# Third layer norm made by VectorE, attended halves scaled together and added by TensorE, turns and router steps in another order

### What is the reference?

```python
x = x + attn(layernorm(x), qkv_w, qkv_b, out_w, out_b, decay_alpha)
x = x + xattn(layernorm(x), ctx_1024, W_qkv, W_proj, b_proj)
x = x + ffn(layernorm(x), router_w, router_b, expert_w)

def layernorm(x):
    return (x - mean(x)) / sqrt(var(x) + 1e-5)

def xattn(q, kv, ...):                       # per head
    attn = softmax(qh @ kh.T * 32 ** -0.5)
    return (attn @ vh) @ W_proj + b_proj

def ffn(t, ...):
    probs = softmax(t @ router_w.T + router_b)
    top_p, top_i = top_k(probs, 6)
    top_p = top_p / (sum(top_p) + EPS)
    gate = scatter(top_p, top_i)             # 16 gates a token, 10 of them zero
    acc = maximum(sum(gate), EPS)
    out = sum_e(t @ expert_w[e] * gate[:, e])
    return out / acc + EPS * sum(top_p)
```

### Which lines change?

The third norm's rows (x minus mean, times the inverse deviation) are made in one VectorE operation instead of a shift on VectorE and an Identity activation on ScalarE. The two attended halves are scaled in one VectorE operation over a view that takes both, and TensorE adds them by two accumulating products with the identity; GpSimd's addition and a wait of VectorE are gone. That turn stands in step 4 of the next group instead of 5, and its hi and lo copies at the head of step 5. In the router, scaling by the inverse sum and masking become one operation. The residual's turn of sequence 1 gets a point of its own, "tail7", one expert after the gates' turn.

```diff
-STD_AT, NORM_AT, TURN_AT, ROUTE_AT = (5, 2), (5, 3), (5, 4), (6, 0)
+TURN_STEP = 4
+NORM_AT, TURN_AT, ROUTE_AT = (5, 3), (5, 4), (6, 0)
...
-        ("tail5", [("R", 1)]), ("tail6", [("G", 1), ("I", 1)])):
+        ("tail5", [("R", 1)]), ("tail6", [("G", 1)]), ("tail7", [("I", 1)])):
...
-        att2 = ring("att2", 2, [T, HB, HD], F32)
-        av_hi, av_lo = at("av_hi", [T, HB, HD], F32), at("av_lo", [T, HB, HD], F32)
+        av = ring("av", 2, [T, 2, HB, HD], F32)
...
-                pool.wait_ge(nrm, 3 * u + 3)
-
-                need(pool, at_tr, u - 1)
-                pool.tensor_tensor(att2[u % 2][:], av_hi[:], av_lo[:], ALU.add).then_inc(att_rd, 1)
...
+                if (u, c) == NORM_AT:
+                    inverse_std(ln3, 0)
+                if c == TURN_STEP + 1 and u > 0:
+                    attended_again_hi(u - 1)
                 act.wait_ge(st_mm, n + 1)
...
-                if c == 5 and u > 0:
-                    attended_again_hi(u - 1)
...
-                if (u, c) == STD_AT:
-                    inverse_std(ln3, 0)
-                if (u, c) == NORM_AT:
-                    normalised(ln3, 0)
...
             inverse_std(ln3, 1)
-            normalised(ln3, 1)
...
+            def normalised_whole(st, b):
+                dve.wait_ge(st.rec, b + 1)
+                dve.tensor_scalar(xn[b][:], X[:, b, :], mv[:, b, 0:1], rstd[:, b:b + 1], ALU.subtract,
+                                  ALU.mult).then_inc(st.xn, 1)
...
-                need(dve, att_rd, u)
-                dve.reciprocal(rden[:].unsqueeze(2), pv[:, :, HD:HD + 1]).then_inc(nrm, 1)
-                dve.wait_ge(nrm, 3 * u + 1)
-                scale = rden[:].unsqueeze(2).to_broadcast([T, HB, HD])
-                dve.tensor_tensor(av_hi[:], pv[:, :, 0:HD], scale, ALU.mult).then_inc(nrm, 1)
-                dve.tensor_tensor(av_lo[:], pv[:, :, HD + 1:VW], scale, ALU.mult).then_inc(nrm, 1)
+                dve.reciprocal(rden[:].unsqueeze(2), pv[:, :, HD:HD + 1]).then_inc(inv, 1)
+                dve.wait_ge(inv, u + 1)
+
+                need(dve, at_tr, u - 1)
+                parts = bass.AP(pv.tensor, pv.offset, [list(pv.ap[0]), [VW, HB], [HD + 1, 2], [1, HD]])
+                dve.tensor_tensor(av[u % 2][:].rearrange("q i j d -> q j i d"), parts,
+                                  rden[:].unsqueeze(2).unsqueeze(2).to_broadcast([T, HB, 2, HD]),
+                                  ALU.mult).then_inc(att_rd, 1)
...
-                chain(dve.tensor_tensor(ex_b, ex_b, share(b, 1), ALU.mult))
-                chain(dve.tensor_tensor(ex_b, ex_b, mask[:, b, :], ALU.mult))
+                chain(dve.scalar_tensor_tensor(out=ex_b, in0=ex_b, scalar=gsum[:, b, 1:2], in1=mask[:, b, :], op0=ALU.mult,
+                                               op1=ALU.mult))
...
+                if c == TURN_STEP + 1 and u > 0:
+                    attended_again_lo(u - 1)
                 if c == PV_LAG and u > 0:
                     normalise(u - 1)
                 evacuate((u, c))
-                if c == 5 and u > 0:
-                    attended_again_lo(u - 1)
...
-                if (u, c) == STD_AT:
-                    scale_shift(ln3, 0)
+                if (u, c) == NORM_AT:
+                    normalised_whole(ln3, 0)
...
-            scale_shift(ln3, 1)
+            normalised_whole(ln3, 1)
...
             evacuate("tail6")
+            evacuate("tail7")
...
-                pe.transpose(psum[:, 6 + u % 2, 300:300 + T], att2[u % 2][:].rearrange("q j d -> q (j d)"),
-                             ident[0:T, 0:T]).then_inc(at_tr, 1)
+                for i in range(2):
+                    mm = pe.matmul(psum[:, 6 + u % 2, 300:300 + T], av[u % 2][:, i, :, :].rearrange("q j d -> q (j d)"),
+                                   ident[0:T, 0:T], start=(i == 0), stop=(i == 1))
+                mm.then_inc(at_tr, 1)
...
-                if c == 5 and u > 0:
+                if c == TURN_STEP and u > 0:
                     turn_attended(u - 1)
...
-                if e == 2:
-                    fill("tail6")
+                if e in (2, 3):
+                    fill(f"tail{e + 4}")
```

More of the change, by code:

```diff
@@ L299, in decoder_layer @@
         st_mm, p_exp, p_los, pv_mm = sem("st_mm"), sem("p_exp"), sem("p_los"), sem("pv_mm")
-        nrm, att_rd, at_tr, at_hi, at_lo = sem("nrm"), sem("att_rd"), sem("at_tr"), sem("at_hi"), sem("at_lo")
+        inv, att_rd, at_tr, at_hi, at_lo = sem("inv"), sem("att_rd"), sem("at_tr"), sem("at_hi"), sem("at_lo")
         lg_set, top_dve, lg_exp, x2e_set = (sem(n) for n in ("lg_set", "top_dve", "lg_exp", "x2e_set"))
@@ L306, in decoder_layer @@
         STACK_DMAS = 3
-        TOP_STEPS = 16
+        TOP_STEPS = 15
         def need(eng, s, v):
@@ L582, in _ @@
                 add_bias(ln2, b, pb_row)
-            def add_parts(u):
-                pool.wait_ge(nrm, 3 * u + 3)
-                need(pool, at_tr, u - 1)
-                pool.tensor_tensor(att2[u % 2][:], av_hi[:], av_lo[:], ALU.add).then_inc(att_rd, 1)
             for n in range(NSTEP):
@@ L596, in _ @@
                                    ALU.subtract).then_inc(p_los, 1)
-                if c == PV_LAG and u > 0:
-                    add_parts(u - 1)
                 for chunk in SPLIT_AT.get((u, c), []):
                     split(chunk)
-                if (u, c) == (NU - 1, NC - 1):
-                    add_parts(NU - 1)
             def add_expert(i, cols):
```

### Where does the old version spend its time?

How to read it: one execution, slowest core, us unless ns; L and a number is a source line. 1 busy time by engine, 2 the same in 40 slices (tenths; PEclk the granted TensorE clock), 3 DMA queues, 4 the chain that set the end, 5 groups by cost and what they waited for, 6 DMA issues and landing times.

```text
span 257.2 us, 6391 instructions; the slowest of 8 cores (252.3 to 257.2 us)
## 1 busy us (share of the span) xinstructions
PE 226.3 (88%) x2567; PEld 173.5 (67%) x2567; DVE 174.3 (68%) x314; ACT 150.9 (59%) x369; POOL 129.8 (50%) x133
## 2 busy tenths in 40 slices
PE   7497799999999799898898966898879698999994
PEld 3385347555585566575565645797769598999994
DVE  2748489585452656868786887676635894999633
ACT  2767897994462166787967877569533460943000
POOL 5098806603162023565655554446699208218682
PEclk9889799999999999999999999599999799999999
DMA  6999663302997992019917990000577068670001
GB/s 145 312 276 357 237 232 118 115 0 53 122 334 107 121 262 108 3 33 121 300 50 105 190 363 11 3 0 3 97 212 313 9 117 317 223 293 0 3 0 64
DMA packets 11752, 36.83 MB, mean 143 GB/s; under 512 B 5506, under 2 KB 6274, under 8 KB 8778
## 3 DMA queue, kind: packets, MB, share of 16 engines
q1 hardware_dynamic: 11724, 36.44, 52.8%
HBM read 30.96 MB, written 0.42 MB: 122 GB/s over the span
## 4 chain that ended last, share of the span: by engine, by line
PE 59%; ACT 11%; DVE 10%; DMA 9%; issue 4%; SPq 3%; POOL 2%; ACTq 0%; DVEq 0%; POOLq 0%
PE psum L1215 45%; DMA raw<-ctx 7%; PE psum L1414 3%; DVE negm L1072 3%; PE psum L1421 3%; ACT P_hi L822 2%; DMA QS<-qx_hi 2%; ACT P L823 2%; PE psum L1464 2%; PE psum L1261 2%; POOL P_lo L595 2%; ACT ew_hi L642 2%; PE psum L1438 2%; DVE ew_lo L856 1%; ACT probs L718 1%
## 5 line engine op out<-in xcount | busy, mean ns | idle before, releaser
L595 POOL TENSOR_TENSOR P_lo<-P,P_hi 128x400 f16<-128x400 f32 (+1 forms) x48 | 45.7, 953 | 52.1 <-ACT P L823 51.8
L1215 PE MATMUL psum<-nT_lo,ew_hi 128*128 128x100 f16 (+1 forms) x368 | 69.0, 228 | 1.0 <-issue 1.0
L1215 PE MATMUL psum<-nT_hi,ew_hi 128*128 128x100 f16 (+1 forms) x368 | 68.9, 228 | 0.5 <-DVE gateT L1007 0.5
L1215 PE MATMUL psum<-nT_hi,ew_lo 128*128 128x100 f16 (+1 forms) x368 | 68.9, 228 | 0.0
L856 DVE SCALAR_TENSOR_TENSOR ew_lo<-raw,ew_hi 128x512 f16<-128x512 f32 x64 | 49.3, 809 | 9.5 <-ACT ew_hi L642 9.4
L642 ACT ACTIVATE ew_hi<-raw 128x512 f16<-128x512 f32 x64 | 37.5, 628 | 17.1 <-DMA raw<-expert_w 11.6
L609 POOL TENSOR_TENSOR acc<-acc,tmp 128x800 f32<-128x800 f32 (+1 forms) x15 | 25.0, 1665 | 26.4 <-DVE tmp L969 24.7
L1215 PEld LDWEIGHTS psum<-nT_hi,ew_lo 128*128 128x128 f16 x368 | 37.0, 101 | 1.1 <-issue 1.1
L1215 PEld LDWEIGHTS psum<-nT_hi,ew_hi 128*128 128x128 f16 x368 | 37.1, 101 | 0.7 <-DVE gateT L1007 0.6
L1215 PEld LDWEIGHTS psum<-nT_lo,ew_hi 128*128 128x128 f16 x368 | 37.0, 100 | 0.1
L1072 DVE TENSOR_REDUCE negm<-psum 100x1 f32<-100x722 f32 x32 | 29.0, 906 | 9.5 <-PE psum L1414 9.2
(11 more groups left out here) (157 smaller groups left out, 506.2 us busy)
## 6 DMA issues: line engine op xcount, KB each, us to landing
raw<-expert_w SPq DMA_DIRECT2D x16, 1024.0 KB, 13.0
raw<-xqkv_w SPq DMA_DIRECT2D x3, 1024.0 KB, 9.7
raw<-ctx SPq DMA_DIRECT2D x4, 722.0 KB, 9.0
KS<-k_hi SPq DMA_DIRECT2D x8, 361.0 KB, 6.8
raw<-qkv_w SPq DMA_DIRECT2D x2, 1024.0 KB, 12.0
KS<-k_lo SPq DMA_DIRECT2D x4, 361.0 KB, 9.9
raw<-qkv_w SPq DMA_DIRECT2D x2, 512.0 KB, 7.1
raw<-out_w SPq DMA_DIRECT2D x1, 1024.0 KB, 6.2
```

The lines of the kernel that those rows point to most:

```text
L595: pool.tensor_tensor(P_lo[r][0:m, 0:HB * T], P32[r][0:m, :], P_hi[r][0:m, 0:HB * T], ALU.subtract).then_inc(p_los, 1)
L1215: mm = pe.matmul(dst, a, b, start=(n == 0), stop=(n == 3 * KD - 1), skip_group_check=parts > 1)
```

### What were the times without the change?

| stretch (us) | TensorE busy | VectorE | ScalarE | GpSimd | granted clock |
|---|---|---|---|---|---|
| 93 to 105 | 12.00 | 8.18 | 9.48 | 5.59 | 1.00 |
| 141 to 153 (loop) | 10.12 | 9.51 | 9.76 | 6.56 | 1.00 |
| 153 to 165 (loop, third norm of sequence 0) | 8.24 | 9.15 | 8.55 | 6.48 | 0.85 |
| 165 to 177 (loop) | 12.00 | 8.92 | 7.92 | 5.50 | 0.86 |
| 184 to 205 (tail1 to tail6) | 17.27 | 11.32 | 7.97 | 14.72 | 0.94 |
| 205 to 257 (experts) | 47.59 | 38.40 | 15.26 | 24.98 | 0.99 |

### What was expected?

It took TensorE, ScalarE and VectorE to share the loop's limit, then a serial chain, with TensorE nearly full from 205 us. About 2.0 us (up to 3) behind the loop plus 0 to 1 in it gave 2 to 3.5 less: 258.6 us, range 254.8 to 262.3.

### Faster or slower?

The kernel now needs 0.71% more time.

The changed kernel takes 260.42 us (median of 12 runs, 258.94 to 262.94). The kernel before, run beside it, has a median of 262.45 us with a wide spread (258.31 to 274.04). Over the runs outside the chip's slower state, the only ones that this and every later ratio uses, the ratio is 1.0071 (95% interval 1.0041 to 1.0101), although the raw medians, drawn up by such runs of the kernel before, point the other way. The change makes the kernel 0.7% slower, about 1.8 us (1.1 to 2.6).

What follows compares the result with a forecast made beforehand.

Steps and rivals of the forecast that it cites:

- The turn of the residual's rows one product later: Behind the loop, second sequence: the turn for the residual stands one product later, which hides its 0.50 us.
- The loop gets 0 to 1 us shorter: Loop over head groups: VectorE's savings and TensorE's added product nearly cancel, leaving 0 to 1 us less.
- one more product of 0.27 us: Loop: TensorE takes on one more product of 0.27 us in each group, eight times.
- the forecast 0.1 us a group: Loop: VectorE swaps two 0.29 us operations for one of twice the size, perhaps 0.1 us less in each group.
- The way to the other side: Loop: the earlier turn makes TensorE wait 0.5 us or more per group for VectorE's scaling, the clock dips, 264 us.
- The norm's rows 0.5 us less: Chain behind the loop: one VectorE operation of about 0.50 us replaces 0.17 and 0.82 us; 0.5 us less with hand-over.
- The router's fused step about 1.0 us less: Router behind the loop: scaling and mask, 0.68 and 0.97 us, become one operation of 0.5 to 0.9 us; about 1.0 less.
- TensorE's 1.9 us wait for the gates: Behind the loop: of TensorE's 1.9 us wait for the gates, about 1.0 us goes.
- The shorter standstill might buy clock: Behind the loop: a shorter TensorE standstill may spare the granted clock's dip, raising about 2.0 us saved to up to 3.

Runs made afterwards that it cites:

- the first four experiments: Changed kernel with residual's turn put back (0.998), VectorE's copy behind four splits (0.998), attended part put back (0.998); kernel before with one scaling and two products (1.0039).

### Why was the prediction wrong?

The loss has two causes of about the same size, each larger than what the shorter chain behind the loop gave back (0.9 us).

The first is the new way to add the attended halves, by two f32 products of TensorE in an earlier step. It costs 1.3 us in the loop and 0.39 us behind it. With the attended part alone put back, the loop's groups and the way from the last weighted values to the sum with the residual return to the kernel before to the hundredth (11.88 to 11.49 us in the second group, 5.43 to 5.04 us behind the loop). With one transpose in place of the two products, at the new place, 1.3 of the 1.7 us go.

The second is that the residual's turn of sequence 1 was moved behind one more expert. VectorE's copy of that turn stands ahead of 12 split operations, and VectorE then stood idle for 2.05 us ahead of it in place of 0.56. From the gates' turn to the end the changed kernel takes 54.6 us on cores at full clock, the kernel before 53.1 us (54.6 and 53.5 in the medians of eight cores). With only that turn put back it is 53.1 us again where nothing else delays VectorE, and the ratio to the kernel before falls from 1.007 to 0.998. With TensorE's order untouched and only VectorE's copy put behind four of the splits it is 52.4 us on three cores. On four others the gates, which go through memory, then came too late and VectorE stood 1.3 to 1.9 us for them.

Point by point:

- The turn of the residual's rows one product later hides its 0.50 us, and TensorE is nearly full from 205 us on, so that what is saved ahead of it moves the end: this step failed. It read TensorE's busy share as a limit. The 0.50 us of waiting went, but TensorE's wait for VectorE's gate multiplication grew from 0.6 to 2.0 us. From VectorE's first split to the end it is 51.6 us in the kernel before, in the change and with the turn put back, so the end follows VectorE's list.
- The loop gets 0 to 1 us shorter: failed in sign, 1.3 us more over groups 2 to 5 and 8 (a group is four heads' pass through the loop; the sixth and seventh together take 25.15 us in the change on cores at full clock, and 25.09 with the attended part put back). On TensorE's side the price was read as one more product of 0.27 us. The 0.27 us is a duration, with the pipeline's depth in it. In the order of starts the transpose takes 0.10 us and the two f32 products 0.49 us, so the step costs 0.39 us. The kernel before held a row that warned of it: its four f32 products that turn the maxima, 110.37 to 111.15 us, are recorded as eight and take 0.78 us, about 0.2 us each. The Trainium skill's "TensorE: Matmul & The Clock Gate", section "Terms", says that transpose mode is 4 times faster for FP32. The Trainium skill's "FP8 and Floating Point Precision", section "TensorE Precision Notes", gives a true FP32 product four passes. The trace agrees in direction: about 0.245 us for a product against 0.10 us, 2.5 times, in two recorded products each, and the measured step is what counts here. On VectorE's side the forecast 0.1 us a group was about right: from start to next start the two scalings hold the engine for 0.41 us, the one that replaced them for 0.34 us. It shortened nothing: with only the scaling and the products changed, the third to fifth groups take the time of the kernel before.
- The way to the other side that it named was a turn that waits for VectorE's scaling, with 264 us. The time went that way, and not for that reason. The turn does not wait: it follows 0.19 us behind the start of the four score products. The loss in the loop was the products' own time and their place.
- The norm's rows 0.5 us less: the size came out by luck. From the variance to the router's logits the second sequence took 5.15 to 5.86 us (median of the cores 5.54) and takes 4.69 to 5.40 (median 4.93). But the new operation took 0.55 to 1.26 us and not 0.50, always with a GpSimd operation beside it, and the old shift 0.16 to 0.86 us, read as 0.17 on one core. Another run with the old norm had a median of 5.20 us, and the runs with the new one 4.9 to 5.4 us.
- The router's fused step about 1.0 us less, and as much of TensorE's 1.9 us wait for the gates: one core's numbers taken for all. The fused operation took 0.55 to 0.68 us, as forecast. From logits to gates it was 4.85 us on five cores and 5.75 to 5.88 us on three, the slowest among them, and it is 4.3 to 4.5 us now: 0.4 us less on most cores. The 0.97 us of the masking stands on those three, where VectorE's operation overlapped one of GpSimd; on the other five it took 0.17 or 0.18 us, and TensorE's wait for the gates was 0.9 to 1.1 us already.
- The shorter standstill might buy clock, up to 1 us: it did not. The mean granted clock, over the runs that the ratios use, is 0.974 with the change and 0.972 for the kernel before (beside the first four experiments).

The parts sum to 1.3 - 0.6 + 1.5 = 2.2 us more on cores at full clock, or to 1.8 us with the median end of all eight cores; measured are 1.8 us (1.1 to 2.6). The forecast of 258.6 us, 3.3 us less, also stood near the far end of its own sum of 2 to 3.5 us.

### What carries over to other kernels?

Before moving a piece of work to hide a wait, look at what stands behind its consumer in the other engines' lists: a wait of half a microsecond on one engine can cost nothing, while the same delay ahead of another engine's queue that reaches to the end costs all of it. When that queue is made shorter, look for what comes next: here it was a transfer through memory. Price an instruction on TensorE by the step between starts, not by its duration, and an f32 product apart from an f32 transpose. Where engines take turns in a loop, a cost on one is paid only where the others are not already late: look at the first, a middle and the last pass, and at the stretch behind the loop. Read a duration on all cores before it goes into a sum.

### What did the runs show of the hardware?

An f32 product with the identity (100 by 128 weights, 100 columns) is recorded as two loads and two products and takes about 0.245 us of TensorE's order; an f32 transpose of the same shape is recorded once and takes 0.10 us.

A VectorE operation on 100 x 16 f32 values took 0.18 us on one core and 0.96 us on another. The long one, on core 6 of the kernel before, beside the GpSimd operation that ran then:

```profile
198.91 1.04 POOL L618 TENSOR_TENSOR plain<-plain,gateB 128x400 f32<-128x400 f32 x1
199.02 0.96 DVE L1118 TENSOR_TENSOR ex<-ex,mask 100x16 f32<-100x16 f32 x1
200.01 0.17 DVE L1119 TENSOR_REDUCE gsum<-ex 100x1 f32<-100x16 f32 x1
```

It began 0.11 us into GpSimd's f32 operation and ended 0.03 us behind it (199.98 against 199.95 us), while the reduction next to it, with one tensor operand, took 0.17 us. On core 4 the same operation started 0.02 us ahead of GpSimd's and took 0.18 us:

```profile
197.98 0.18 DVE L1118 TENSOR_TENSOR ex<-ex,mask 100x16 f32<-100x16 f32 x1
198.00 1.06 POOL L622 TENSOR_TENSOR acc<-acc,plain 128x400 f32<-128x400 f32 x1
```

That fits a VectorE operation with two tensor operands waiting for GpSimd's to end, but two such operands cannot be the whole condition. The scaling of the residual's rows (100 x 512 f32, one tensor and one column) took 0.49 us in the change on the four cores without a GpSimd operation beside it and 1.02 to 1.15 us on the four with one. The new operation for the norm's rows ended 0.28 us behind a GpSimd operation on seven of the eight cores. No experiment was made on it.

The first part of the gates on their way back from memory (450 KB) took 4.4 to 7.1 us from issue to landing in the kernel before, by the core, 4.3 to 7.4 us in the change, and 4.2 to 7.8 us with VectorE's copy moved.
